# Forming two weight products from float32 tiles in 32 matmuls instead of from split tiles in 96

**Profiler page.** How to read it: one execution, slowest core, us unless ns; L and a number is a source line. 1 busy time by engine, 2 the same in 40 slices (tenths; PEclk the granted TensorE clock), 3 DMA queues, 4 the chain that set the end, 5 groups by cost and what they waited for, 6 DMA issues and landing times.

```text
span 1426.6 us, 17642 instructions
## 1 busy us (share of the span) xinstructions
PE 1419.1 (99%) x6248; PEld 1174.5 (82%) x6248; DVE 841.3 (59%) x1636; ACT 486.4 (34%) x921; POOL 553.3 (39%) x517
## 2 busy tenths in 40 slices
PE   9999999999999999999999999999999999999998
PEld 7888888888888888888888888888888888888886
DVE  5455655656556556556565565565565665655647
ACT  5332343332433323433324333234333243332332
POOL 1123344423344323444233444234442334442445
PEclk9999999999999999999999999999999999999999
DMA  8114432344432344323444323443234443234332
GB/s 287 52 67 148 148 117 67 123 134 147 133 93 92 125 145 147 118 74 117 133 147 140 92 88 125 143 147 118 81 111 131 147 146 93 83 125 142 119 119 89
DMA packets 82865, 173.02 MB, mean 121 GB/s; under 512 B 10656, under 2 KB 10912, under 8 KB 78752
## 3 DMA queue, kind: packets, MB, share of 16 engines
q1 hardware_dynamic: 82320, 172.01, 38.1%
q10 hardware_dynamic: 528, 0.79, 0.2%
HBM read 105.64 MB, written 33.55 MB: 98 GB/s over the span
## 4 chain that ended last, share of the span: by engine, by line
PE 99%; DVE 0%; issue 0%; DVEq 0%
PE bank L242 24%; PE bank L240 24%; PE bank L241 24%; PE bank L268 8%; PE bank L266 8%; PE bank L267 8%; PE bank L286 1%; PE bank L291 1%; PE bank L290 1%; PE bank L277 0%; DVEq L32 0%; DVE y L513 0%; DVE stats L518 0%; DVE mean_var L521 0%; DVE x_t_hi L523 0%
## 5 line engine op out<-in xcount | busy, mean ns | idle before, releaser
L629 POOL TENSOR_TENSOR y<-y,bo_bc 128x512 f32<-128x512 f32 x128 | 161.7, 1296 | 667.6 <-DMA y<-in_x 667.6
L351 ACT ACTIVATE probs<-bank,neg_max 128x512 f32<-128x512 f32 x128 | 87.8, 686 | 522.8 <-DVE neg_max L484 522.8
L643 POOL TENSOR_TENSOR y<-y,gamma_bc 128x512 f32<-128x512 f32 x120 | 151.8, 1299 | 124.8 <-ACT y L357 124.8
L240 PE MATMUL bank<-x_t_hi,m_qk_hi 128*128 128x512 f32 x512 | 199.2, 389 | 0.0
L241 PE MATMUL bank<-x_t_lo,m_qk_hi 128*128 128x512 f32 x512 | 199.2, 389 | 0.0
L242 PE MATMUL bank<-x_t_hi,m_qk_lo 128*128 128x512 f32 x512 | 199.2, 389 | 0.0
L240 PE MATMUL bank<-m_vo_hi,x_t_hi 128*128 128x512 f32 x512 | 199.2, 389 | 0.0
L241 PE MATMUL bank<-m_vo_lo,x_t_hi 128*128 128x512 f32 x512 | 199.2, 389 | 0.0
L242 PE MATMUL bank<-m_vo_hi,x_t_lo 128*128 128x512 f32 x512 | 199.2, 389 | 0.0
L240 PE MATMUL bank<-x_t_hi,q_t_hi 128*128 128x512 f32 x512 | 199.2, 389 | 0.0
L241 PE MATMUL bank<-x_t_lo,q_t_hi 128*128 128x512 f32 x512 | 199.2, 389 | 0.0
(11 more groups left out here) (77 smaller groups left out, 2055.0 us busy)
## 6 DMA issues: line engine op xcount, KB each, us to landing
x_t_raw<-in_xT SPq DMA_DIRECT2D x32, 1024.0 KB, 8.2
adj_raw<-in_adj SPq DMA_DIRECT2D x32, 1024.0 KB, 5.6
y<-in_x SPq DMA_DIRECT2D x32, 1024.0 KB, 5.3
p_raw<-blocks SPq DMA_DIRECT2D x504, 64.0 KB, 2.0
out_y<-y SPq DMA_DIRECT2D x30, 1024.0 KB, 10.2
out_y<-y SPq DMA_DIRECT2D x8, 256.0 KB, 2.1
p_raw<-in_wvT SPq DMA_DIRECT2D x4, 256.0 KB, 5.8
y<-in_wo SPq DMA_DIRECT2D x4, 256.0 KB, 6.0
```

The lines of the kernel that those rows point to most:

```text
L240: pe.matmul(bank[:], a_hi[:, c, a_cols], b_hi[:, c, :], start=(c == 0), stop=False)
L629: pool.tensor_tensor(y[par][:, i, :], y[par][:, i, :], bo_bc[:], ALU.add).then_inc(resid_ready, 1)
L643: pool.tensor_tensor(y[par][:, i, :], y[par][:, i, :], gamma_bc[:], ALU.mult).then_inc(scaled, 1)
```

**Starting point.**

- time, median of 3 runs: 1428.0 us (1427.92 to 1428.83)
- time of the profiled execution: 1428.36 us
- its span: 1426.6 us
- TensorE (PE) busy: 1419.1 us, 99%, 6248 matmuls
- TensorE weight load (PEld) busy: 1174.5 us, 82%
- VectorE (DVE) busy: 841.3 us, 59%
- ScalarE (ACT) busy: 486.4 us, 34%
- GpSimd (POOL) busy: 553.3 us, 39%
- granted TensorE clock, mean: 0.999 of full speed

**Computes.**

```python
Q = x @ Wq
K = x @ Wk
V = x @ Wv
sc = jnp.einsum('bld,bmd->blm', Q, K) * scale
mask = adj == 0
sc = jnp.where(mask, -jnp.inf, sc)
...
w = jax.nn.softmax(sc, axis=-1)
out = jnp.einsum('blm,bmd->bld', w, V)
y = x + out @ Wo + bo
return layer_norm(y, gamma, beta)
```

**Change tried.** The products `m_qk` and `m_vo` are formed by one matmul per step, on the float32 tiles as the DMA wrote them. The splits of the weights and their two semaphores are gone, TensorE waits for the loads themselves, two of the eight warm matmuls are taken away, and the load of `x` into `y[1]` waits for the products instead of the splits.

```diff
-        w_part = [v[0], v[1], p_t, q_t]
...
-        WARM = 8
+        WARM = 6
...
-            sp.wait_ge(w_lo, 4 * C + 1)
+            sp.wait_ge(m_ps, 2 * C)
             sp.wait_ge(x_loaded, 16)
             load_x(1, 1)
...
             for k in range(2):
-                (a_hi, a_lo), (b_hi, b_lo) = w_part[2 * k], w_part[2 * k + 1]
+                a, b = w_raw[2 * k], w_raw[2 * k + 1]
                 for c in range(C):
-
-                    pe.wait_ge(w_hi, 2 if k == 0 and c == 0 else 2 * (C * k + c + 1) + 1)
+                    if k == 0 and c == 0:
+                        pe.wait_ge(first_loaded, 16)
+                        pe.wait_ge(part_loaded[0], 16)
+                    else:
+                        pe.wait_ge(w_loaded[C * k + c], 32)
                     for d in range(C):
                         if k == 0 and c == 0 and d == 1:
-                            pe.wait_ge(w_hi, 3)
-                        pe.matmul(banks[4 * k + d][:], a_hi[:, c, cols(d)], b_hi[:, c, :], start=(c == 0), stop=False)
-                    pe.wait_ge(w_lo, 2 * (C * k + c + 1) + 1)
-                    for d in range(C):
-                        bank = banks[4 * k + d]
-                        pe.matmul(bank[:], a_hi[:, c, cols(d)], b_lo[:, c, :], start=False, stop=False)
-                        done = pe.matmul(bank[:], a_lo[:, c, cols(d)], b_hi[:, c, :], start=False, stop=(c == C - 1))
+                            pe.wait_ge(part_loaded[1], 16)
+                        done = pe.matmul(banks[4 * k + d][:], a[:, c, cols(d)], b[:, c, :], start=(c == 0), stop=(c == C - 1))
                         if c == C - 1:
                             done.then_inc(m_ps, 1)
...
-            act.wait_ge(first_loaded, 16)
-            high(w_part[1][0][:, 0, :], w_raw[1][:, 0, :], w_hi)
-            for n, part in enumerate(FIRST):
-                act.wait_ge(part_loaded[n], 16)
-                high(w_part[0][0][:, 0, part], w_raw[0][:, 0, part], w_hi)
-            for k in range(1, 2 * C):
-                act.wait_ge(w_loaded[k], 32)
-                for w in (2 * (k // C), 2 * (k // C) + 1):
-                    high(w_part[w][0][:, k % C, :], w_raw[w][:, k % C, :], w_hi)
...
-            dve.wait_ge(w_hi, 1)
-            low(w_part[1][1][:, 0, :], w_raw[1][:, 0, :], w_part[1][0][:, 0, :], w_lo)
-            for n, part in enumerate(FIRST):
-                dve.wait_ge(w_hi, n + 2)
-                low(w_part[0][1][:, 0, part], w_raw[0][:, 0, part], w_part[0][0][:, 0, part], w_lo)
-            for k in range(1, 2 * C):
-                for w in (2 * (k // C), 2 * (k // C) + 1):
-                    dve.wait_ge(w_hi, 2 * k + w % 2 + 2)
-                    low(w_part[w][1][:, k % C, :], w_raw[w][:, k % C, :], w_part[w][0][:, k % C, :], w_lo)
```

More of the change, by code:

```diff
@@ L85, in graph_attention @@
         x_loaded = sem("x_loaded")
-        w_hi = sem("w_hi")
-        w_lo = sem("w_lo")
         m_ps = sem("m_ps")
```

**Effect.** New time over old: 1.0034, so close to no change.

The kernel takes 1433.18 us after the change (median of 7 runs, 1432.66 to 1434.14), against 1428.11 us before (7 runs beside them): 5.07 us more, ratio 1.0034, 95% interval 1.0025 to 1.0044. It became slower.

What follows compares the result with a forecast made beforehand. TensorE was taken to bound the kernel throughout: float32 products cost 7.2 us more, less 0.4 to 0.8 us at the start, some 0.46 us of it lost again, ending 6 us later; 1434 us predicted, range 1431 to 1440.

Steps and rivals of the forecast that it cites:

- what the weight products take moves the end by the same amount: Weight products before the first queries: no gap follows them, so time more or less there moves the kernel's end equally.
- the splits taken from ScalarE and VectorE bring nothing: Splits of the weights: the prediction's sum has no term for work taken from ScalarE and VectorE.
- a float32 matmul is four passes, priced like four split matmuls, 0.907 us: Weight products: four passes at 0.227 us make 0.907 us, 32 matmuls 29.0 us, 7.2 us more than the split ones.
- weight loads of 0.19 us that are not hidden: Weight products: if not hidden, loads add 6 us at once per float32 matmul, 24 us at once per pass.
- 0.4 to 0.8 us given back at the start, part of it lost again: Start of the weight products: 0.4 to 0.8 us earlier without the split wait; slower first passes may take back some 0.46 us.
- 6 us: End of the weight products: near 33.5 us, 6 us later than before.
- 7.2: Weight products: us added by 32 float32 matmuls (29.0 us) over 96 split ones (about 21.8 us).
- 0.46: First passes of the products: us possibly lost if they still run at the slower pitch of the warm matmuls.
- two passes, the loads set the pace: Weight products: float32 matmul costs two passes, 32 take 14.5 us, loads set the pace, kernel about 1420 us; faster 0.06.

**Why the prediction was right, and which of its terms was off.**

The kernel became 5.07 us slower (1428.11 to 1433.18 us, ratio 1.0034, interval 1.0025 to 1.0044), because a float32 matmul costs 0.858 us of TensorE against 0.227 us for one on split tiles. That makes 32 x 0.858 = 27.46 us where three times as many split ones take 96 x 0.227 = 21.76 us, on the engine that makes 99% of the chain. With only the second product changed, 16 float32 matmuls took 13.73 us in place of an estimated 10.9 us (48 x 0.227), and the kernel took 1431.18 us beside 1428.62 us, ratio 1.002 (1.001 to 1.0029).

**Forecast: what the weight products take moves the end by the same amount.** Right. The first queries moved from 27.33 to 32.10 us, 4.77 us, and the span grew by 4.8 us. With both products formed twice the kernel took 1460.87 us: 32 more float32 matmuls added 27.7 us, about the 27.46 us that they cost at 0.858 us each.

**Forecast: the splits taken from ScalarE and VectorE bring nothing.** This was implied by a sum with no term for them, and it held. They lost 8.7 and 9.9 us of busy time, and TensorE kept its 99% of the chain.

**Forecast: a float32 matmul is four passes, priced like four split matmuls, 0.907 us.** A cost of about four was borne out; the price was somewhat too high. A float32 matmul costs 0.858 us, which is 0.2145 us per pass if there are four. The term that was mis-sized is the 0.907 us, which took the 0.227 us distance of split matmuls over to the float32 passes; it made the sum 1.5 us too long (29.0 for 27.46 us). That the array forms all partial products of two parts was the prediction's reason for four, and no run here shows what a pass does. The Trainium skill, "FP8 and Floating Point Precision", section "TensorE Precision Notes", gives true FP32 four passes through the array. The trace agrees in cost, nearly: 0.858 us is 3.8 times 0.227 us. It shows two records per matmul and not the passes inside them.

**Forecast, as an addition in the range: weight loads of 0.19 us that are not hidden.** They are hidden. A float32 matmul stands in the trace as two records 0.43 us apart, and the trace left room for the other reading, since a weight load of 0.19 us and 0.24 us without one make up each record's 0.43 us. But with every float32 matmul cut into two of 256 columns, with twice the weight loads, a record took 0.216 us and the kernel 1433.45 us; a load outside the matmul in each record would have made it about 1445 us, as an estimate. The cost goes with the columns sent, not with the loads.

**Forecast: 0.4 to 0.8 us given back at the start, part of it lost again.** The first product started 0.78 us earlier (4.70 to 3.92 us). The first block of the weights then took longer than its matmuls at their later distance, by 0.72 us after the change and 0.87 us before. So the start gained 0.93 us in all, while the matmuls cost 5.70 us more (27.46 less 21.76), and 5.70 - 0.78 - 0.15 = 4.77 us is the shift of the queries. The prediction had 6 us. The terms that it names make about 7 us (7.2, less 0.4 to 0.8, plus 0.46); its 6 us is the distance of its end near 33.5 us from the 27.33 us before, and the old loss of 0.87 us, which it did not name, lies in that 27.33 us. The rest of the difference is mainly the price of the float32 matmul.

**Forecast as the way to a gain: two passes, the loads set the pace.** A float32 matmul has the price of about four, so this did not come. With the same 32 matmuls on bfloat16 views of the weights, without the lower 16 bits and with one record each in the trace, the kernel took 1424.65 us beside 1428.62 us for the kernel before. So the float32 matmuls' cost alone turns a gain into the loss; the other parts of the change, fewer warm matmuls and no split ahead of the first matmul, gained the 0.93 us above. In that run the load and split of the first x tile set the start of the queries, at 20.47 us.

What stays open: whether each of the two records of a float32 matmul sends its columns twice at full rate or once at half rate. Both give the same times here.

**What to carry to other kernels.**

Count TensorE's work by what a matmul on each type of tile was measured to cost, not by the number of matmul instructions: one float32 matmul was worth 3.8 split ones here, so three split matmuls that leave out low by low were cheaper than one that looks simpler. The splits ran on engines that were not the bottleneck and cost nothing while TensorE made the chain; removing them brought only the wait before the first matmul, under 1 us. Before reading a gap between weight loads as a load that is not hidden, change the number of columns and see which of the two scales.

**What the runs showed of the hardware that was not expected.**

- A float32 matmul on 128x512 stands in the trace as two records 0.429 us apart, each with a weight load of 0.19 us. Per pass, if there are four, 0.2145 us is less than the 0.227 us of a split (float32r) matmul of the same size.
- The first matmul after the float32 ones has a record that starts early and is long (at 31.70 us, 0.79 us), where others of its kind are 0.39 to 0.40 us. The weight loads, which run one matmul ahead, put its start at 32.10 us.
- In the run with the weights read as bfloat16, TensorE waited 4.70 us for the first x tile, and the granted clock then read 0.50 from 20 to 25 us, the 1.2 GHz level. The queries stood 0.43 us apart there instead of 0.23 us. In the kernels before and after, where the products fill the time up to the queries, the clock read 1.00 in this stretch.
